# Two attention stages: every pass of TensorE reads 128 rows, and GpSimd alone makes the low parts in the sixteen heads

### What does this kernel compute?

```python
q = jnp.einsum('bsd,hqd->bhsq', x, w_q)      # 16 heads, 64 wide, 2048 tokens
k = jnp.einsum('bsd,hqd->bhsq', x, w_k)
v = jnp.einsum('bsd,hvd->bhsv', x, w_v)
scores = jnp.einsum('bhsq,bhtq->bhst', q, k)
masked = jnp.where(causal, -jnp.inf, scores)
weights = jax.nn.softmax(masked / jnp.sqrt(dq), axis=-1)
out = jnp.einsum('bhst,bhtv->bhsv', weights, v)
return jnp.einsum('bsf,df->bsd', cat, w_o)
```

### Which lines change?

In the sixteen heads, OWNER gives all 40 low parts of a head to GpSimd. The max pass reads all 128 rows of `q_hh` and `k_lh` (the high query twice, against the low and the high key) in place of 64 rows of `q_hh` and `k_h1`; so it waits for the copy of the high query and for the low parts of the projection, and the score step waits for the copy of the high key. In the rotary heads the one-row pass becomes a 128-row pass: `minus_one` and `max_row` get 127 rows of zeros, set once by GpSimd at the start of the stage.

```diff
--- before.py
+++ after.py
@@ -206,7 +206,7 @@
     AHEAD = 4
     LAG = 2
 
-    OWNER = [int(n % 5 in (0, 2, 4)) for n in range(NS)]
+    OWNER = [1 for n in range(NS)]
 
     def preparation(par):
         prep = [("proj", 0, 0.5), ("high", 0, 0.9), ("low", 0, 2.2), ("proj", 1, 0.5), ("high", 1, 0.9), ("low", 1, 1.8)]
@@ -490,13 +490,14 @@
                     width = min(BANK, (t + 1) * P - c * BANK)
                     diag = c == t // PER
                     if t % PER == 0 and c == 0:
-                        pe.wait_ge(kh_copied[t // PER], 16 * h + 16)
+                        pe.wait_ge(qh_copied[t // PER], 16 * h + 16)
+                        pe.wait_ge(proj_free, USES * h + t // PER + 1)
                     banks = max_banks(h)
                     if n >= len(banks):
                         pe.wait_ge(max_done, NC * h + n + 1 - len(banks))
                     dst = banks[n % len(banks)]
-                    mm = pe.matmul(dst[:, 0:width], q_hh[par][0:DH, t * P:(t + 1) * P],
-                                   k_h1[par][0:DH, c * BANK:c * BANK + width], start=True, stop=not diag)
+                    mm = pe.matmul(dst[:, 0:width], q_hh[par][:, t * P:(t + 1) * P],
+                                   k_lh[par][:, c * BANK:c * BANK + width], start=True, stop=not diag)
                     if diag:
                         mm = pe.matmul(dst[:, width - P:width], sh.identb[:], sh.mask_qk[:],
                                        start=False, stop=True)
@@ -512,7 +513,7 @@
                     width = BANK - P * r
                     diag = k >= PER * qb
                     if k == 0:
-                        pe.wait_ge(qh_copied[qb], 16 * h + 16)
+                        pe.wait_ge(kh_copied[qb], 16 * h + 16)
                     if n == 0:
                         pe.wait_ge(mrow_loaded[par], loads(h, par))
                     if n >= 2 or not (known(h) and h == 0):
@@ -640,6 +641,7 @@
     RB = BANK // RW
     SCALE = float(D) ** -0.5
     AHEAD = 4
+    CONSTS = 4 + heads
     LAG = 2
     PREP = [("rotate", 0, 1.5), ("rotate", 1, 1.5)]
     for b in range(BLOCKS):
@@ -668,8 +670,8 @@
         part_max = sb("part_max", [P, T, T // PER])
         row_max = sb("row_max", [P, T])
         turned_max = [sb(f"turned_max{i}", [T, P], F32R) for i in range(heads)]
-        max_row = [sb(f"max_row{i}", [1, N], F32R) for i in range(heads)]
-        minus_one = sb("minus_one", [1, P], F32R)
+        max_row = [sb(f"max_row{i}", [P, N], F32R) for i in range(heads)]
+        minus_one = sb("minus_one", [P, P], F32R)
         one = sb("one", [P, 1])
         probs = [sb(f"probs{i}", [P, BANK]) for i in range(AHEAD)]
         ph = [sb(f"ph{i}", [P, BANK], F32R) for i in range(AHEAD)]
@@ -746,16 +748,21 @@
             sp.dma_start(table[:], table_dram).then_inc(table_loaded, 16)
             sp.dma_start(wv[:], wv_dram).then_inc(wv_loaded, 16)
             sp.dma_start(wo[:], wo_dram).then_inc(wo_loaded, 16)
+            sp.wait_ge(consts, CONSTS)
             for h in range(heads):
                 sp.wait_ge(turned_out, h + 1)
-                sp.dma_start(max_row[h][:].bitcast(F32), turned_max[h][:].bitcast(F32))\
+                sp.dma_start(max_row[h][0:1, :].bitcast(F32), turned_max[h][:].bitcast(F32))\
                   .then_inc(mrow_loaded[h], 16)
 
         @block.gpsimd
         def _(pool):
-            pool.memset(minus_one[:].bitcast(F32), -1.0).then_inc(consts, 1)
+            pool.memset(minus_one[:].bitcast(F32), 0.0).then_inc(consts, 1)
             pool.memset(one[:], 1.0).then_inc(consts, 1)
             pool.memset(part_max[:], LOWEST).then_inc(consts, 1)
+            for h in range(heads):
+                pool.memset(max_row[h][:].bitcast(F32), 0.0).then_inc(consts, 1)
+            pool.wait_ge(consts, CONSTS - 1)
+            pool.memset(minus_one[0:1, :].bitcast(F32), -1.0).then_inc(consts, 1)
 
             def emit(what, n, h):
                 if what == "rotate":
@@ -832,7 +839,7 @@
                 mm.then_inc(v_psum, 1)
             pe.wait_ge(vl_ready, BLOCKS)
             pe.wait_ge(w_loaded, 16)
-            pe.wait_ge(consts, 3)
+            pe.wait_ge(consts, CONSTS)
 
             def emit(what, n, h):
                 if what == "rotate":
@@ -922,7 +929,7 @@
         def _(dve):
             norm_vector(dve, norm, sh.x)
             standardize(dve, norm, u, sh.x, u_ready)
-            dve.wait_ge(consts, 3)
+            dve.wait_ge(consts, CONSTS)
             for g in range(BLOCKS):
                 dve.wait_ge(vh_ready, g + 1)
                 ts = slice(PER * g, PER * g + PER)
```

### Where does the old version spend its time?

How to read it: one execution, slowest core, us unless ns; L and a number is a source line. 1 busy time by engine, 2 the same in 40 slices (tenths; PEclk the granted TensorE clock), 3 DMA queues, 4 the chain that set the end, 5 groups by cost and what they waited for, 6 DMA issues and landing times. The chain is left out here.

```text
span 1967.4 us, 28481 instructions
## 1 busy us (share of the span) xinstructions
PE 1635.0 (83%) x7384; PEld 1027.3 (52%) x7384; DVE 1275.5 (65%) x3386; ACT 994.5 (51%) x2084; POOL 698.8 (36%) x690
## 2 busy tenths in 40 slices
PE   2275689993275769999999999999999999999977
PEld 2144456663143425566566566566565565565653
DVE  6683768546783675766666666676576666666647
ACT  0243224451243333666656656656656656656663
POOL 1023225571023241434334334434433433434443
PEclk9967789995577766999999999999999999999988
DMA  3312100002212000000000000001001001000000
GB/s 87 40 51 75 55 1 1 1 1 64 42 51 75 13 24 20 11 23 20 11 21 19 14 17 19 14 17 24 9 17 25 13 12 25 13 12 22 0 13 22
DMA packets 45056, 48.88 MB, mean 25 GB/s; under 512 B 7008, under 2 KB 31360, under 8 KB 44800
## 3 DMA queue, kind: packets, MB, share of 16 engines
q1 hardware_dynamic: 42880, 43.41, 9.2%
q0 software_dynamic: 2048, 4.20, 0.8%
HBM read 25.16 MB, written 5.51 MB: 16 GB/s over the span
## 5 line engine op out<-in xcount | busy, mean ns | idle before, releaser
L321 POOL TENSOR_TENSOR a_pl<-a_probs,a_ph 128x512 fp32r<-128x512 f32 (+3 forms) x384 | 455.7, 1190 | 725.5 <-ACT a_probs L444 576.5
L438 ACT ACTIVATE a_ph<-a_s 128x512 fp32r<-128x512 f32 (+3 forms) x640 | 342.0, 534 | 400.4 <-PE a_s L522 241.4
L596 DVE TENSOR_REDUCE a_part_max<-a_s 128x1 f32<-128x512 f32 (+2 forms) x628 | 363.6, 605 | 157.1 <-PE a_s L498 104.3
L444 ACT ACTIVATE a_probs<-a_s 128x512 f32<-128x512 f32 (+3 forms) x640 | 340.1, 531 | 0.0
L537 PE MATMUL a_o<-a_ph,a_vh 128*65 128x512 f32 (+3 forms) x640 | 273.7, 428 | 17.4 <-ACT a_ph L438 16.4
L498 PE MATMUL a_s<-a_k_h,a_q_hh 64*128 64x512 f32 (+2 forms) x628 | 258.3, 448 | 6.3 <-DVE a_part_max L596 4.4
L321 DVE TENSOR_TENSOR a_pl<-a_probs,a_ph 128x512 fp32r<-128x512 f32 (+3 forms) x256 | 202.4, 795 | 65.7 <-ACT a_probs L444 63.6
L544 PE MATMUL a_o<-a_pl,a_vh 128*65 128x512 f32 (+3 forms) x640 | 231.8, 362 | 5.6 <-DVE a_pl L321 5.5
L521 PE MATMUL a_s<-a_q_hh,a_k_lh 128*128 128x512 f32 (+3 forms) x640 | 234.2, 366 | 2.3 <-DMA a_q_lm<-a_max_row 2.3
L522 PE MATMUL a_s<-a_q_lm,a_k_h 128*128 128x512 f32 (+3 forms) x640 | 235.5, 368 | 0.0
L539 PE MATMUL a_o<-a_ph,a_vl 128*64 128x512 f32 (+3 forms) x640 | 230.7, 361 | 0.0
(11 more groups left out here) (429 smaller groups left out, 2663.6 us busy)
## 6 DMA issues: line engine op xcount, KB each, us to landing
a_k_h<-a_k_lh SPq DMA_DIRECT2D x64, 128.0 KB, 2.2
a_q_hh<-a_q_hh SPq DMA_DIRECT2D x64, 128.0 KB, 2.3
f0a_w<-w SPq DMA_DIRECT2D x16, 256.0 KB, 3.1
f0b_w<-w SPq DMA_DIRECT2D x16, 256.0 KB, 3.0
a_table<-rot_table SPq DMA_DIRECT2D x1, 2048.0 KB, 8.3
f0a_keys<-f0a_keys_dram SPq DMA_DIRECT2D x16, 112.0 KB, 6.7
f0b_keys<-f0b_keys_dram SPq DMA_DIRECT2D x16, 112.0 KB, 5.9
f0a_nrm_dram<-f0a_nrm SPq DMA_DIRECT2D x1, 1024.0 KB, 4.5
```

The source lines that it names most:

```text
L321: engine.tensor_tensor(pl[n % AHEAD][:, 0:width], probs[n % AHEAD][:, 0:width], ph[n % AHEAD][:, 0:width].bitcast(F32), ALU.subtract)\
L438: act.activation(ph[n % AHEAD][:, 0:width], s2[n % 2][:, 0:width], ACT.Exp, scale=SCALE).then_inc(ph_ready, 1)
L444: act.activation(probs[n % AHEAD][:, 0:width], s2[n % 2][:, 0:width], ACT.Exp, scale=SCALE).then_inc(exp_done, 1)
L596: dve.reduce_max(part_max[:, t, c:c + 1], bank[:, 0:width], AX.X).then_inc(max_done, 1)
```

### What were the times without the change?

| | |
|---|---|
| Times of 3 runs | 1969.64, 1972.11, 1973.39 us |
| Span of the profiled execution | 1967.4 us, mean granted TensorE clock 0.910 |
| PE busy | 1635.0 us (83%), 7384 matmuls |
| PEld (weight loads) busy | 1027.3 us (52%) |
| VectorE busy | 1275.5 us (65%) |
| ScalarE busy | 994.5 us (51%) |
| GpSimd busy | 698.8 us (36%) |
| 64-row score passes of the sixteen heads (L498) | 628 recorded, 448 ns each |
| 128-row score passes of the sixteen heads (L521) | 640, 366 ns each |
| Low parts on GpSimd (L321) | 384, 1190 ns each |
| Low parts on VectorE (L321) | 256, 795 ns each |

### Did it help?

New time over old: 0.9121, so faster.

The changed kernel takes 1798.61 us (median of 4 runs, 1794.85 to 1799.51) where the one before takes 1970.88 us on the same chip: a ratio of 0.9121, with a 95% interval of 0.9107 to 0.9135, so 172 us less. The profiled execution spans 1797.8 us, and its mean granted clock is 0.902, against 0.910.

The account below looks back on a forecast made before the run. The prediction took TensorE to set the pace in the sixteen heads, with GpSimd staying below it. From 1972 us it took off 160 for the heads and 15 for the rotary stage and added 5 of stalls: 1802 us, range 1770 to 1850.

Parts of the forecast that it names:

- The main cause: On TensorE, in the sixteen heads and rotary stage: removing switches between 128-row and shorter passes saves time, with no pass removed.
- The total: Whole kernel: 1802 us, range 1770 to 1850 us, with chance 0.94 of faster.
- The head as a whole: Each of the sixteen heads: about 62 us after the change, against 72.4 us before.
- The switch in the sixteen heads: TensorE's max passes: without the change of row count, 10 us less per head, 160 us for sixteen.
- The 12 us: Upper figure per head in the sixteen heads: 40 max passes at 0.30 us extra each.
- The 7.6 us: Lower figure per head: weight-load idle time in 400 us, less 35 us waiting for VectorE or ScalarE, leaving 41.8 us.
- The owner change: Low parts in the sixteen heads: GpSimd stays below TensorE, at most 53 us per head; stalls cost 5 us in all.
- The rotary stage: One-row pass there: 80 times at up to 0.28 us, about 20 us at most; 15 us less taken.
- The way to a slower kernel: Sixteen heads: GpSimd sets the pace at 1.85 us per low part, 74 us per head, about 1995 us; slower: chance 0.04.

### Why was the prediction right, and which steps of it missed?

**The main cause, predicted and shown.** The gain comes from TensorE no longer switching between passes that read 64 rows (or one) and passes that read 128. With the 128-row max pass alone in the sixteen heads the kernel took 1847.7 us in place of 1969.8, so 122 of the 172 us; with only the rotary stage's one-row pass made 128 rows it took 1943.3 us, 26.5 us less. That it is the row count, and not the other operand or the moved waits, is shown by the old pass with 65 rows in place of 64: 1851.6 us. Most of the cost lies where the row count changes. In the trace of before a 64-row pass starts 0.33 us after a 128-row one and the next 128-row pass 0.42 us after it, against 0.22 to 0.24 us between two 128-row passes, so a lone 64-row pass of 512 columns costs 0.29 us more than its place among equals. When the 64-row pass alone is replaced, the distances from start to start at the borders of these passes shrink by 57.8 us in front and 53.2 us behind, 111 of the 124.8 us that the stage gains. A smaller part is paid between two 64-row passes as well. There the second of a pair starts 0.34 us behind the first, and never under 0.33 us in the 159 cases of the trace,

```profile
1249.34 0.50 PE L498 MATMUL a_s<-a_k_h,a_q_hh 64*128 64x512 f32 x1
...
1249.68 0.39 PE L498 MATMUL a_s<-a_k_h,a_q_hh 64*128 64x512 f32 x1
```

and in the changed kernel the second 128-row pass of a pair starts 0.23 us behind it:

```profile
1101.71 0.40 PE L499 MATMUL a_s<-a_k_lh,a_q_hh 128*128 128x512 f32 x1
...
1101.94 0.40 PE L499 MATMUL a_s<-a_k_lh,a_q_hh 128*128 128x512 f32 x1
```

The Trainium skill, in "TensorEngine Tiling (Array Packing)", Key Properties, says that changing the tiling mode drains TensorE. The trace agrees as far as the borders go, 0.29 us for a lone 64-row pass. That 64 rows make another mode than 128 is an inference from the run with 65 rows, and the 0.10 us between two 64-row passes would be no change of mode; its cause stays open.

**The total.** I forecast 1802 us and measured 1798.6. The head as a whole came out: 62 us forecast, and 40 steps out of 256 in 400 us, 62.5 us, measured. That both are so near is luck: three terms of the sum missed and nearly cancelled. The sum was 160 us for the sixteen heads, 15 us for the rotary stage and 5 us lost to the owner change; measured are 125, 25 and a gain of 22 us.

**The switch in the sixteen heads, sized too high.** I took 10 us per head, between 7.6 us by the idle time of the weight loads and 12 us by 40 times the 0.30 us read for a lone pass. The pass alone gave 124.8 / 16 = 7.8 us per head, and on top of the owner change (a stage of 1186.8 us down to 1052.3) 8.4 us. The 12 us counts all 40 max passes of a head as alone and at full width, but they stand in 30 stretches per head, and a border gave 0.12 us in front and 0.11 us behind on average. The 7.6 us came from 76.8 us of idle time in 400 us ahead of two weight loads, that of the 64-row pass and that of the pass behind it, of which 35 us were taken off as true waits for VectorE and ScalarE. That was nearly the right number by a wrong reading. With the 128-row pass alone, 33.4 us of idle time are left ahead of these loads in the same 400 us, but they are other waits: with VectorE freed of its low parts, the wait of the max weights that the profile gave to VectorE stayed at 23.1 us (23.0 before), and it fell to 8.2 us when only the row count changed. Most of it was the switch.

**The owner change, wrong in sign.** I charged 5 us of stalls for GpSimd. The owner change alone made the kernel 13 us faster (1956.6 us), and on top of the 128-row passes it took 22 us off the stage (1074.4 to 1052.3 us). I had asked only whether GpSimd would become the pace. It did not: 640 low parts take 707.5 us, 44 us per head of 62.5, and the weight loads that need them wait 1.6 us for them in all. I had not asked what the subtraction on VectorE did to its neighbours. With sixteen such subtractions per head put back on VectorE, whose results nobody reads, the kernel took 1831.3 us, against 1798.6. With sixteen row maxima of the same median length (676 and 684 ns) in their place it took 1801.6 us. So VectorE's time was free, and the cost is an operation on VectorE with two inputs in SBUF beside GpSimd's: it lasts up to 1804 ns where the maximum lasts 689 at most, and GpSimd's own goes from 1298 to 1404 ns. That it is not the longer output is shown by VectorE's low parts of the key in the same run, with one input in SBUF, one in PSUM and 512 columns of output on 64 rows: none took over 694 ns, though 36 of 62 began beside GpSimd's. TensorE then waits at three places: in front of the output projection for VectorE's residual additions (its starts come 13.8 us later in sum than in the changed kernel), for GpSimd's low parts (10.4 us), and for the banks of the max passes (9.8 us). The Trainium skill, in "SBUF — State Buffer", Who interferes with whom, says that a VectorE instruction with two SBUF inputs contends with a GpSimd instruction that reads SBUF, and that one with at most one, outside the 2-port perf modes, does not. Both runs agree. The 33 us are more than the 22 us that the change took away. In the test GpSimd makes all 40 low parts beside the sixteen, not 24, which is the likely reason and is not tested by itself.

**The rotary stage, sized too low.** I had put 80 times 0.28 us at about 20 us, where it is 22, and cut it to 15 us, since GpSimd's sums are long there. The stage lost 25.0 us. The trace has the 80 passes in the same places before and after: the distances in front of them shrank by 7.4 us and behind them by 14.7 us, which is 0.28 us per pass, so nothing took any of it back. The other 3 us came elsewhere in the stage, and their cause stays open.

**The way to a slower kernel** was GpSimd at 1.85 us per low part, 74 us per head. Freed from VectorE's subtractions its mean for 512 columns fell from 1332 to 1290 ns. The 1995 us that I gave for that way do not follow from its 74 us either: 16 heads of 74 in place of 72.4 us add 26 us to 1972, and with the 15 us of the rotary stage off the kernel would take 1983 us.

### What carries over to other kernels?

Look at the row counts of neighbouring matmuls: a short contraction between full ones costs TensorE a break before and behind it, so pad it with zero rows or with other rows that do no harm. Putting the short ones side by side saves less: the second of a pair still starts 0.34 us behind the first, 0.1 us more than a full pass would. Read the starts of consecutive matmuls rather than the label on the idle time: a gap that is there whatever the named engine does is not that engine's. When two engines share elementwise work, price the pair: work with two SBUF inputs on VectorE beside GpSimd lengthened both here, while a reduction with one input ran beside it for nothing that could be told from the noise.

### What did the runs show of the hardware that was not expected?

- One row more is enough. 65 rows give 118 of the 122 us that 128 rows give, and the idle time ahead of the weight loads falls from 120.7 to 42.2 us. Two other kinds of passes of the kernel before bear this out: a pass of 65 rows (the output projection) starts 0.23 us behind a 128-row pass of 512 columns, and the pass behind one with 128 rows and 64 columns of weights starts 0.23 us after it, so neither pays the break.
- With sixteen subtractions per head put back on VectorE, one of 512 columns takes 684 ns at most where it meets no low part of GpSimd and up to 1804 ns beside one, over 1.1 us more. That is nearly one whole operation of GpSimd, whose median is 1287 ns in that run.
- Sixteen row maxima per head that nobody needs, some 0.68 us each at full width and 256 in all, left the kernel within 3 us: idle time of VectorE was free, although TensorE waits for it at places, and somewhat longer with the maxima (13.3 in place of 8.4 us ahead of the output projection's weights).
